# The first step's norm, split and turns made in the setup block, and later turns of h issued at another place

**Profile.** One profiled execution on the slowest core, in us unless ns is written; L12 is line 12 of the kernel. 1 busy time (PEld: TensorE's weight loads), 2 busy tenths in 40 slices (PEclk: granted clock), 3 DMA queues, 4 the chain that ended last, 5 costly groups with the idle time before them and its releaser, 6 DMA issues. The chain is left out here.

```text
span 1336.2 us, 29371 instructions
## 1 busy us (share of the span) xinstructions
PE 1207.0 (90%) x10802; PEld 816.1 (61%) x10802; DVE 653.3 (49%) x1396; ACT 479.2 (36%) x1039; POOL 499.1 (37%) x437
## 2 busy tenths in 40 slices
PE   1398899989989938999999789999999999999997
PEld 1366676766667626777777544444444467777775
DVE  4667778888888647843333312222222222332333
ACT  3444554555555426232223123333333311111111
POOL 0446556656655520055430122222222133433444
PEclk9699999999999978999999989999999999999999
DMA  5267987787688757333432477888878744344333
GB/s 181 59 174 190 203 234 188 205 221 211 194 218 226 178 151 237 112 96 96 95 95 95 94 169 195 191 189 190 189 192 194 165 144 142 142 143 141 142 142 127
DMA packets 272493, 218.72 MB, mean 164 GB/s; under 512 B 199648, under 2 KB 205920, under 8 KB 272416
## 3 DMA queue, kind: packets, MB, share of 16 engines
q1 hardware_dynamic: 257728, 180.82, 51.0%
q0 software_dynamic: 13008, 35.99, 9.3%
q10 hardware_dynamic: 1680, 0.81, 0.2%
HBM read 116.50 MB, written 56.77 MB: 130 GB/s over the span
## 5 line engine op out<-in xcount | busy, mean ns | idle before, releaser
L1294 PE MATMUL gu<-xT,WG 128*128 128x256 f16 x3072 | 347.6, 274 | 20.4 <-DMA x1s<-x_dram 17.1
L1294 PEld LDWEIGHTS gu<-xT,WG 128*128 128x128 f16 x3072 | 301.4, 98 | 70.1 <-DVE WD L1581 17.4
L1305 PE MATMUL rgu<-WG,raw 128*128 x876 | 214.4, 382 | 13.5 <-issue 12.4
L1275 POOL DMA_INDIRECT raw<-xs_dram,slots x73 | 69.0, 945 | 294.3 <-DMA raw<-raw 236.6
L1720 DVE SCALAR_TENSOR_TENSOR actv<-gu,up_inv,sg 128x512 f32<-128x512 f32 x64 | 48.0, 751 | 252.1 <-ACT sg L1557 251.9
L682 PE MATMUL ring<-hT,qkvT 128*128 128x256 f16 x1024 | 122.9, 277 | 41.8 <-issue 22.8
L1557 ACT ACTIVATE sg<-gu,gate_inv 128x512 f32<-128x512 f32 x64 | 43.9, 686 | 307.9 <-PE gu L1294 307.9
L1312 PE MATMUL yp<-WD,ah 128*128 128x512 f16 x512 | 152.3, 379 | 1.0 <-DVE al L1725 1.0
L1305 PEld LDWEIGHTS rgu<-WG,raw 128*128 128x128 f16 x876 | 86.1, 98 | 102.8 <-issue 17.8
L682 PEld LDWEIGHTS ring<-hT,qkvT 128*128 128x128 f16 x1024 | 99.5, 99 | 58.0 <-issue 38.4
L1788 POOL DMA_INDIRECT raw<-y_dram,gidx x64 | 63.7, 996 | 146.2 <-DVE ys L1701 102.7
(11 more groups left out here) (225 smaller groups left out, 1771.3 us busy)
## 6 DMA issues: line engine op xcount, KB each, us to landing
y_dram<-raw SPq DMA_DIRECT2D x72, 256.0 KB
xl<-in_L_attn_x SPq DMA_DIRECT2D x16, 512.0 KB, 4.1
wraw<-in_L_ffn_w_gate_up SPq DMA_DIRECT2D x16, 512.0 KB, 4.6
xs_dram<-xs SPq DMA_DIRECT2D x16, 512.0 KB, 3.5
xT_dram<-x SPq DMA_DIRECT2D x16, 512.0 KB, 2.7
xr<-in_L_attn_x SPq DMA_DIRECT2D x16, 512.0 KB, 5.5
x_dram<-x SPq DMA_DIRECT2D x32, 256.0 KB, 2.1
xT<-xT_dram SPq DMA_DIRECT2D x16, 512.0 KB, 6.4
```

Source lines behind the costliest of these rows:

```text
L1275: pool.indirect_dma_start(out=xg[:, r % XG], out_offset=None, in_=xs_dram, in_offset=bass.IndirectOffsetOnAxis(ap=slots[:, r, 0:1], axis=0 ...
L1294: ins = pe.matmul(gu[:, h, f * tokens:(f + 1) * tokens].rearrange("p (u t) -> p u t", u=B), w[:, kk, b, a0:a0 + P], x[:, :, a * KT + kk, : ...
L1305: ins = pe.matmul(gu[bank][:], x(kk, a), w[:, 0, kk, b, :], start=(i == 0), stop=(i == len(done) - 1))
```

**Old kernel.**

| what | value |
|---|---|
| median of 3 runs | 1345.54 us (1344.08 to 1350.52) |
| the profiled execution's own time | 1337.88 us |
| its span | 1336.2 us |
| TensorE busy | 1207.0 us (90%) |
| VectorE, ScalarE, GpSimd busy | 653.3, 479.2, 499.1 us |
| TensorE busy in the first slice of 40 (33 us) | 1 tenth |

**Reference program.**

```python
x = L0_attn_x                     # (2, 2048, 512)
xn = layernorm(x)
h = rmsnorm(xn, qkv_norm_w)
q, k, v = h @ ternary(qkv_w).T    # ternary: clip(round(w / mean|w|), -1, 1) * mean|w|
for chunk in range(16):           # 128 rows, 16 heads of 32
    o = scale * (((q @ k.T) * mask) @ v + lam_t * (q @ S))
    S = lam_T * S + (k * lam_rev).T @ v
attn = rmsnorm(rmsnorm(o, norm_w), proj_norm_w) @ ternary(proj_w).T
# mixture: 8 experts, 2 per token, and a shared expert
ffn = sum_e combine[e] * (silu(xn @ gate_e) * (xn @ up_e)) @ down_e + shared(xn)
out = x + attn + ffn
```

**Change tried.** The load of the first step's x goes ahead of the weights. Statistics, xn, h, both splits and both turns of step 0 are made in the setup block, and the attention block's prologues no longer have them. The exponentials come before the sums on ScalarE; the mask product goes ahead on GpSimd; the scales of the norm weights are found while weights land. The sum of proj_w is taken apart from those of qkv_w. In the attention block, the turns of h of step 1 are issued at the end of SyncE's prologue, and those of step n+2 at the end of step n, behind store_xT and ahead of store_x1(1); before, a step issued the next step's turns behind load_xl.

```diff
+                sp.dma_start(xl[:, 0], x_steps[0]).then_inc(xl_in[0], 16)
                 for i in range(WPARTS):
                     w, a = (qkv_w, i * DIM) if i < WPARTS - 1 else (proj_w, 0)
                     sp.dma_start(wnat[:, i * KT:(i + 1) * KT],
                                  w[a:a + DIM].rearrange("(n p) c -> p n c", p=P)).then_inc(in_w[i], 16)
-                for n in range(2):
-                    sp.dma_start(xl[:, n], x_steps[n]).then_inc(xl_in[n], 16)
-
-            SMALL = 16 * (1 + HPT + 4)
+                sp.dma_start(xl[:, 1], x_steps[1]).then_inc(xl_in[1], 16)
+
+                for u in range(B):
+                    wait_apart(sp, S["hl_ready"], u + 1, S["sp_passed"])
+                    sp.dma_start_transpose(hT[:, u], hs[:, u].rearrange("p a c -> p (a c)")).then_inc(hT_in[u], 16)
+                for u in range(B):
+                    wait_apart(sp, S["xlow_ready"], u + 1, S["sp_passed"])
+                    sp.dma_start_transpose(x16[:, 0, u], xs[:, u].rearrange("p a c -> p (a c)")).then_inc(xT_in[u], 16)
...
-                    act.dma_start(s_b[:], s.rearrange("(a h) -> a h", a=1).to_broadcast([P, HEADS])).then_inc(in_small, 16)
-                    for h in range(HPT):
-                        act.dma_start(s_p[HD * h:HD * h + HD, :],
-                                      s.rearrange("(g j) -> j g", j=HPT)[h:h + 1, :].to_broadcast([HD, KT])
-                                      ).then_inc(in_small, 16)
+                    act.dma_start(s_b[:], s.rearrange("(a h) -> a h", a=1).to_broadcast([P, HEADS])).then_inc(s_in, 16)
                     for dst, src in ((qnw_b, qkv_nw), (nw_b, norm_w), (pnw_b, proj_nw)):
-                        act.dma_start(dst[:], src.rearrange("(a h) -> a h", a=1).to_broadcast([P, DIM])).then_inc(in_small, 16)
-                    act.dma_start(wg[:], w_gate.rearrange("(k p) e -> p k e", p=P)).then_inc(in_small, 16)
-
-                for i in range(0, WPARTS, 2):
-                    act.wait_ge(in_w[i], 16)
-                    act.activation(low[:, i * KT:(i + 1) * KT], wnat[:, i * KT:(i + 1) * KT], ACT.Abs,
-                                   accum_out=asum[:, i:i + 1]).then_inc(sums_ready, 1)
+                        act.dma_start(dst[:], src.rearrange("(a h) -> a h", a=1).to_broadcast([P, DIM])).then_inc(nw_in, 16)
+                    act.dma_start(wg[:], w_gate.rearrange("(k p) e -> p k e", p=P)).then_inc(wg_in, 16)
...
                 act.activation(lamT[:], nsp[:], ACT.Exp, scale=float(P))
                 act.activation(lamrev[:], nsb[:], ACT.Exp, scale=col[:, 0:1])
+                for g in range(KT):
+                    ins = act.activation(lamq[:, g, :], trow[:], ACT.Exp, scale=nsp[:, g:g + 1])
+                ins.then_inc(lam_ready, 1)
                 for i, h in enumerate(mask_heads()):
-                    ins = act.activation(mask[:, i, :], diff[:], ACT.Exp, scale=nsb[:, h:h + 1])
-                ins.then_inc(exp_ready, 1)
+                    act.activation(mask[:, i, :], diff[:], ACT.Exp, scale=nsb[:, h:h + 1]).then_inc(exp_ready, 1)
+
+
+                act.wait_ge(S["ve_ready"], 1)
+                act.activation(sd[:, 0], ve[:, 0], ACT.Sqrt, scale=X_SCALE ** -2).then_inc(S["sd_ready"], 1)
+                act.wait_ge(S["hv2_ready"], 1)
+                act.activation(hsd[:, 0], hv2[:, 0], ACT.Sqrt).then_inc(S["hsd_ready"], 1)
+                last = QT - KT // 2
+                act.wait_ge(in_w[2], 16)
+                act.activation(low[:, last:QT], wnat[:, last:QT], ACT.Abs, accum_out=asum[:, 3:4]).then_inc(sums_ready, 1)
+                for u in range(B):
+                    act.wait_ge(S["hn_ready"], u + 1)
+                    act.activation(hs[:, u, 0], hn[:, u], ACT.Copy).then_inc(S["hh_ready"], 1)
+                act.wait_ge(in_w[3], 16)
+                act.activation(low[:, QT:], wnat[:, QT:], ACT.Abs, accum_out=asum[:, 4:5]).then_inc(psum_ready, 1)
+                for u in range(B):
+                    act.wait_ge(S["xn_ready"], u + 1)
+                    act.activation(xs[:, u, 0], xn[:, 0, u], ACT.Copy).then_inc(S["xhigh_ready"], 1)
...
+                pool.wait_ge(lam_ready, 1)
+                pool.tensor_scalar(lamq[:], lamq[:], SCALE * P_SCALE, None, ALU.mult)
+                pool.wait_ge(valid_ready, 1)
+                for i in range(0, HEADS, KT):
+                    pool.wait_ge(exp_ready, i + KT)
+                    pool.tensor_tensor(mask[:, i:i + KT], mask[:, i:i + KT], valid[:, None, :].to_broadcast([P, KT, P]),
+                                       ALU.mult)
+                for u in range(B):
+                    pool.wait_ge(S["xn_ready"], u + 1)
+                    pool.wait_ge(hw_ready, 1)
+                    pool.tensor_tensor(hn[:, u], xn[:, 0, u], hw_b[:], ALU.mult).then_inc(S["hn_ready"], 1)
                 pool.wait_ge(gmax_ready, 1)
                 pool.partition_all_reduce(nmax[:, 3:4], gmax[:], P, R_MAX).then_inc(gall_ready, 1)
-                pool.wait_ge(exp_ready, 1)
-                pool.wait_ge(valid_ready, 1)
-                pool.tensor_scalar(lamq[:], lamq[:], SCALE * P_SCALE, None, ALU.mult)
-                pool.tensor_tensor(mask[:], mask[:], valid[:, None, :].to_broadcast([P, HEADS, P]), ALU.mult)
+                pool.wait_ge(tern_ready, WPARTS)
+                for u in range(B):
+                    pool.wait_ge(S["xhigh_ready"], u + 1)
+                    pool.tensor_tensor(xs[:, u, 1], xn[:, 0, u], xs[:, u, 0], ALU.subtract).then_inc(S["xlow_ready"], 1)
...
+                def abs_sum(i, part):
+                    v.tensor_reduce(asum[:, i:i + 1], part, AX.XY, ALU.add, apply_absolute_value=True
+                                    ).then_inc(sums_ready, 1)
+
                 v.wait_ge(iota_ready, 1)
                 link(v.tensor_scalar(valid[:], diff[:], 0.0, SCALE * P_SCALE, ALU.is_ge, ALU.mult))
                 v.tensor_scalar(diff[:], diff[:], 0.0, None, ALU.max).then_inc(valid_ready, 1)
-                for i in range(1, WPARTS, 2):
-                    v.wait_ge(in_w[i], 16)
-                    v.tensor_reduce(asum[:, i:i + 1], wnat[:, i * KT:(i + 1) * KT], AX.XY, ALU.add,
-                                    apply_absolute_value=True).then_inc(sums_ready, 1)
+                v.wait_ge(s_in, 16)
+                v.tensor_scalar(nsb[:], s_b[:], -1.0, None, ALU.mult)
+                by_row = s_b[:].rearrange("p (g j) -> p j g", j=HPT)
+                for j in range(HPT):
+                    own = slice(HD * j, HD * j + HD)
+                    ins = v.tensor_scalar(nsp[own], by_row[own, j], -1.0, None, ALU.mult)
+                ins.then_inc(neg_ready, 1)
+
+
+                v.wait_ge(xl_in[0], 16)
+                for u in range(B):
+                    v.bn_stats(stats[:, u], xl[:, 0, u]).then_inc(S["stats_ready"], 1)
+                v.wait_ge(S["stats_ready"], B)
+                v.sem_inc(S["stats_seen"], 1)
+                for u in range(B):
+                    ins = v.bn_aggr(mv[:, 0, u], stats[:, u])
+                ins.then_inc(S["mv_ready"], 1)
+                v.wait_ge(S["mv_ready"], 1)
+                var = mv[:, 0, :, 1]
+                v.tensor_scalar(ve[:, 0], var, LN_EPS, None, ALU.add).then_inc(S["ve_ready"], 1)
+                v.wait_ge(S["ve_ready"], 1)
+                v.reciprocal(rve[:, 0], ve[:, 0]).then_inc(S["rve_ready"], 1)
+                v.wait_ge(S["rve_ready"], 1)
+                v.tensor_tensor(hv[:, 0], var, rve[:, 0], ALU.mult).then_inc(S["hv_ready"], 1)
+                v.wait_ge(S["hv_ready"], 1)
+                v.tensor_scalar(hv2[:, 0], hv[:, 0], F32_EPS, None, ALU.add).then_inc(S["hv2_ready"], 1)
+
+                v.wait_ge(in_w[0], 16)
+                abs_sum(0, wnat[:, 0:KT])
+
+
+                v.wait_ge(nw_in, 48)
+                for i, t in enumerate((qnw_b, nw_b, pnw_b)):
+                    ins = v.tensor_reduce(nmax[:, i:i + 1], t[:], AX.X, ALU.max, apply_absolute_value=True)
+                link(ins)
+                link(v.tensor_scalar(nmax[:, 0:3], nmax[:, 0:3], 1e-12, None, ALU.max))
+                v.tensor_copy(nprod[:, 0:1], nmax[:, 0:1])
+                link(v.tensor_tensor(nprod[:, 1:2], nmax[:, 1:2], nmax[:, 2:3], ALU.mult))
+                link(exponent_floor(v, nexp[:, 0:2], nprod[:, 0:2]))
+                link(v.reciprocal(nrec[:, 0:2], nexp[:, 0:2]))
+                v.tensor_scalar(iscales[:], nexp[:, 0:2], 1.0 / H_POW, None, ALU.mult)
+                link(v.tensor_scalar(scales[:, 0:2], nrec[:, 0:2], H_POW, None, ALU.mult))
+                v.tensor_scalar(hw_b[:], qnw_b[:], scales[:, 0:1], 1.0 / X_SCALE, ALU.mult, ALU.mult).then_inc(hw_ready, 1)
+                v.tensor_scalar(pnw_b[:], pnw_b[:], scales[:, 1:2], None, ALU.mult)
+
+                v.wait_ge(in_w[1], 16)
+                abs_sum(1, wnat[:, KT:2 * KT])
+
+                v.wait_ge(S["sd_ready"], 1)
+                v.reciprocal(rstd[:, 0], sd[:, 0]).then_inc(S["rstd_ready"], 1)
```

(155 more changed lines are left out.)

**Forecast.** It took TensorE's idle time before attention's first matmul and its waits for h in later steps as the limits: 1345.5 - 20 - 17 = 1308.5 us, predicted as 1308 us, range 1297 to 1325 us.

**Outcome.** The kernel now needs 2.8% less time.

| | before | after |
|---|---|---|
| median | 1344.81 us (1339.70 to 1350.52, 4 runs) | 1307.78 us (1304.02 to 1310.05, 4 runs) |
| profiled execution: span | 1336.2 us | 1306.6 us |
| TensorE's first matmul of attention (q0) | 61.37 us | 46.29 us |
| first matmul of the experts | 505.35 us | 469.87 us |
| TensorE's waits ahead of q0 to k1 in the steps | 22.8 us, 14 times | none |

The ratio is 0.9721 with a 95% interval of 0.9675 to 0.9767: 37 us less. The names q0, q1, k0 and k1 stand for the four projections of q and k in a step, in the order in which TensorE makes them; y is the normed output of attention ahead of the last projection, and xl the x that is loaded for a later step. The two profiled executions stand only 29.6 us apart.

What follows compares the result with a forecast made beforehand.

Steps and rivals of the forecast that it cites:

- Three quarters of the 22.8 us, 17 us: Later attention steps: turns issued earlier remove TensorE's fourteen waits before q0; a quarter is held back for the later xl.
- The first stretch gains 20 us, the block ends near 41 us: Start to attention's first matmul: step 0's chain runs under the weights' landing, q0 starts near 41.5 instead of 61.37 us.
- The steps on VectorE: Setup block: ternary pass starts near 24 us; eight passes and the low half of h end near 36 us.
- then GpSimd's low half of x: Setup block, after about 36 us: GpSimd's 2.5 us plus issue of its turns bring the end to about 41 us.
- The strongest way to the other side: Late xl holds up VectorE and projection over 1.4 us more than turns save in 15 steps, leaving about 1347 us.

Runs made afterwards that it cites:

- The setup part alone: The changed kernel with the old order on SyncE, turns of h issued behind store_x1(1) and load_xl; 1335.87 us, ratio 0.9916.

**Why the prediction was right, and which term was off.**

**The total.** 1308 us was forecast as 1345.5 - 20 - 17; the kernel took 1307.78 us. The total hides two mis-sized terms of opposite sign, 4.9 us too much and 3.4 us too little, so that it came out to the microsecond is in part luck. The two stages gained 35.5 us in the profiles, against 37 us forecast and 37 us by the medians.

**The main cause: the issue order on SyncE.** The change issues the transposing DMAs of h, which the next projections wait for, ahead of a step's last store and of the load of the next x (xl). In the changed kernel they start 1.56 us after VectorE begins h's low halves, against 5.23 us before, and TensorE's 22.8 us of waits ahead of the projections are gone. Only this order put into the kernel before gives 1326.27 us against 1346.97 us: 20.7 us less, ratio 0.9846 (0.9811 to 0.9881). Everything else of the change without it gives 1335.87 us, 11.1 us less. So the order is worth 20.7 us alone and, on top of the rest, 28 us by the medians (1335.87 to 1307.78) or 26 us by the ratios (0.9916 and 0.9721), as the two were timed in different groups of runs.

**"Three quarters of the 22.8 us, 17 us": too small.** The forecast kept back a quarter of TensorE's waits, as a later load of the next x (xl) would hold up VectorE. The stage from the first projection to the experts fell from 443.98 to 423.58 us, 20.4 us. That is the whole 22.8 us less 2.4 us, by which TensorE's wait for the turned y grew (10.3 to 12.7 us). That the late xl takes something back was right but counted too high: VectorE waited for it 9.9 us in eleven waits over the attention, and little of that reached TensorE. The clock has hardly a part in this: TensorE's busy time in the stage was 389.64 us before and 388.73 us after, at a mean granted clock of 0.97 both times.

**Why the order was worth more on top of the rest.** With the old order behind the new setup block the stage took 453.27 us, 29.7 us more than in the changed kernel. TensorE stood idle for 58.5 us of it against 34.9 us, and was busy for 394.81 us against 388.73 us with the same matmuls. The 6 us of busy time go with the clock: after a pause of 2.11 us ahead of a projection the granted clock was 0.60 over 4 us, and sixteen matmuls took 3.03 instead of 1.91 us. The Trainium skill (TensorE: Matmul & The Clock Gate, the part on the HAM clock gate) gives the clock two levels, 1.2 and 2.4 GHz; by that, a mean of 0.60 is a mix of both, and the matmul times agree. The length of the pause alone does not tell when the clock falls: in that kernel it fell after three of fourteen pauses (1.96, 2.11 and 2.19 us) and not after others of 2.07 to 2.93 us. In the kernel before, only the one of 3.47 us was followed by slower matmuls (2.52 us), and thirteen of 1.05 to 1.83 us by 1.91 us.

**"The first stretch gains 20 us, the block ends near 41 us": 15.1 us, it ended at about 45.5 us.** The first projection moved from 61.37 to 46.29 us. The steps on VectorE were right: the passes that make the weights ternary ran from 23.67 us (forecast 24) to 35.52 us (forecast 36), the turns of h under them. The step that failed is "then GpSimd's low half of x": it was to follow at 36 us and began at 41.61 us. GpSimd had a reduction across partitions at 33.26 us; its row shows 2.29 us busy and the next instruction came 8.35 us after its start, with 6.06 us of idle time that the trace puts down to nothing ("issue"). The kernel before shows the same, ahead of the mask product with which its setup block ended:
```profile
35.69 0.38 POOL L301 PARTITION_ALL_REDUCE nmax<-gmax  x1 [31.60 <-DVE gmax L348]
42.90 1.53 POOL L304 TENSOR_SCALAR lamq<-lamq 128x512 f32<-128x512 f32 x1 [6.83 <-issue]
```
The rows were there, and the forecast has no term for them. With the reduction moved to 20.30 us the low half of x started right with the last ternary pass (39.95 against 39.87 us), so it was the reduction that held it. GpSimd had also stood idle from 23.57 to 33.26 us, and the high half of x was ready at 27.15 us; no run made the low half of x there, ahead of the last ternary passes.

**Why moving the reduction brought nothing.** That kernel took 1309.38 us (one run) and its first projection came only 0.66 us earlier, because a loss of 5.95 us stood in front of the reduction, so that the weighting of h started at 28.42 instead of 20.84 us and VectorE, which waited 4.12 us for it, ended its ternary passes at 39.87 instead of 35.52 us.
**The strongest way to the other side** in the forecast, a late xl that costs over 1.4 us a step more than the turns save, did not come in the changed kernel, but a place further down shows its kind. With the turns issued behind the store instead of ahead of it, xl was loaded 8.23 us instead of 5.31 us after the low halves began, VectorE waited 36.6 us for it (9.9 us in the changed kernel), and the kernel took 1332.07 us (one run). Of the 24 us lost, 9.7 us are waits of TensorE ahead of the projections, as the turns came late as well; how much of the rest is the load's was not separated. The turns are cheap where the change put them because SyncE would otherwise stand there waiting for the second half of x1, the result to be stored. In the kernel before it had nothing to issue from 207.56 to 211.18 us of the step shown:
```profile
207.21 0.35 SPq L600 DMA_DIRECT2D xT_dram<-x  x1
211.18 0.33 SPq L589 DMA_DIRECT2D x_dram<-x  x1
211.72 0.41 SPq L552 DMA_DIRECT2D xl<-in_L_attn_x  x1
```
The load of xl went only from 4.50 to 5.31 us after the start of the low halves.

**What stays open.** The setup part alone gave 11.1 us by medians, though its first projection stood 14.7 us earlier than before; its stage from the first projection to the experts took 453.27 us against 443.98 us in the profile of the kernel before. Of the 9.3 us, 5.2 us are busy time of TensorE (394.81 against 389.64 us), which goes with more falls of the clock, and the rest is idle time; why the clock fell more often is open. The kernel before was profiled in an execution some 7 us under its median, so how much of that difference is real was not settled.

**What to carry to other kernels.**

In a queue that issues many transfers in one fixed order, place each where its data is ready while the queue would wait for something else anyway, and put first the one that the busiest engine waits for; then check what was pushed back, as one place further down cost 24 us here (one run). When an engine of the setup ends a block, look at its unexplained idle time ("issue") ahead of and behind special instructions: the busy time of a reduction across partitions was 2.29 us and its hold on GpSimd 8.35 us. A total that comes out right does not say that its terms did: compare each with the stage that it stands for.

**What the runs showed of the hardware that was not expected.**

- A reduction across partitions kept GpSimd from its next instruction for 7.2 to 8.9 us after its start in all six kernels (7.21 us before, 8.35 us after), though its own row shows 0.38 to 2.29 us; where it was called early, 5.95 us more stood in front of it.
- With the new setup block and the old issue order, TensorE paused ahead of a step's first projection, and the granted clock fell behind three of fourteen pauses, to a mean of 0.60 over 4 us after one of 2.11 us, but not behind one of 2.93 us. In the kernel before it fell only behind the one of 3.47 us. In the changed kernel, without the pauses, it stood at 1.00 from 100 to 420 us.
- VectorE's low halves of h took 1.28 us for a pair in the setup block, where GpSimd stood idle, and 3.15 us for the same pair in a step, where GpSimd worked beside it. The Trainium skill (SBUF — State Buffer, the section on its two separate sides) says that a VectorE instruction with two SBUF inputs and a GpSimd instruction that reads SBUF lock each other out of a shared port for a whole instruction; the two durations agree with it. No run took GpSimd's work away in a step.
